# Experts chosen from capped exps, their weights computed beside the first products, and a last adjacency block in three parts

## What was changed

The last block's load and transposes go in a half and two quarters, and the order of VectorE's work on the last three blocks is written out anew. The last block's share of the column sum is a product of the centred rows with the reciprocal deviations as the right side, in place of normalised rows with ones. The bias of the logits is a product of its own, accumulated in the same bank. The first softmax is not divided out: as the experts' order is that of min(exp, sum * capacity / N), the two are chosen from these. The second softmax is over the values of the eight largest; the third uses powers on GpSimd. The remainder products (`low_part`) of the last two groups go behind the choice and the weights' split, and the weighting of `W2` has a semaphore of its own. `keep_busy` runs 10 and 24 products in place of 6 and 42. The addition of beta for the last four blocks is one operation at the end.

```diff
-    FILL, WARM = 6, 42
+    FILL, WARM = 10, 24
...
+    QP = QS // 4
...
-            sp.wait_ge(last_in, 16 * Q)
+            sp.wait_ge(last_in[1], 16 * Q)
             sp.wait_ge(turned, 2 * (T - SLOTS + 4))
             sp.dma_start(w1_all.rearrange("d (e f) -> d e f", e=E), W1.rearrange("e d f -> d e f"))\
...
             act.activation(xn_hi[:, (NF - 1) * FW:NF * FW], p_turn[(NF - 1) % 2][:, :], ACT.Copy).then_inc(xnt_copied, 1)
 
             act.wait_ge(exp_asked, 1)
-            act.activation(route[:, EXP_1, :], route[:, LOGITS, :], ACT.Exp, bias=route[:, NEG_MAX_1, 0:1],
+            act.activation(route[:, EXP_1, :], p_logit, ACT.Exp, bias=route[:, NEG_MAX_1, 0:1],
                            accum_out=route[:, SUM_1, 0:1]).then_inc(exp_done, 1)
             act.wait_ge(exp_asked, 2)
-            act.activation(route[:, EXP_2, :], route[:, SCALED, :], ACT.Exp, bias=route[:, NEG_MAX_2, 0:1],
-                           accum_out=route[:, SUM_2, 0:1]).then_inc(exp_done, 1)
-            act.wait_ge(exp_asked, 3)
-            act.activation(route[:, EXP_3, 0:TOPK], route[:, TOP, 0:TOPK], ACT.Exp, bias=route[:, NEG_MAX_3, 0:1],
-                           accum_out=route[:, SUM_3, 0:1]).then_inc(exp_done, 1)
+            act.activation(route[:, EXP_2, :], route[:, TOP, :], ACT.Exp, bias=route[:, NEG_MAX_2, 0:1],
+                           scale=route[:, INV_SUM_1, 0:1], accum_out=route[:, SUM_2, 0:1]).then_inc(exp_done, 1)
...
                 if i == LAST:
-                    for half, landed in enumerate((adj_in[s], last_in)):
-                        cols = slice(half * QS // 2, (half + 1) * QS // 2)
+                    for c0, c1, landed in ((0, 2 * QP, adj_in[s]), (2 * QP, 3 * QP, last_in[0]), (3 * QP, QS, last_in[1])):
                         for q in (0, 2, 1, 3):
...
+            pool.wait_ge(exp_done, 2)
+            pool.wait_ge(weigh, 2)
+            pool.tensor_tensor(route[:, INV_SUM_2, 0:1], route[:, SUM_2, 0:1], neg_one[:, :], ALU.pow).then_inc(weigh, 1)
+            pool.wait_ge(weigh, 3)
+            pool.tensor_scalar(route[:, BELOW_TOP, 0:TOPK], route[:, EXP_2, 0:TOPK], route[:, EXP_2, 0:1],
+                               route[:, INV_SUM_2, 0:1], ALU.subtract, ALU.mult).then_inc(weigh, 1)
+            pool.wait_ge(weigh, 4)
+            pool.tensor_tensor(route[:, EXP_3, 0:TOPK], e_const[:, :], route[:, BELOW_TOP, 0:TOPK], ALU.pow)\
+                .then_inc(top_exp_done, 1)
+            add_beta(T - TC, TC)
...
+            def turn_last(k):
+                dve.wait_ge(last_in[k], 16 * Q)
+                turn_columns(LAST, 2 * QP + k * QP, 3 * QP + k * QP)
...
+            def finish(i):
+                add_high(i)
+                add_low(i)
+                stats2(i)
...
+            turn(LAST, 0)
+            finish(T - 3)
+            normalise(T - 4)
+            aggregate_stats(T - 3)
+            add_high(T - 2)
+            turn_last(0)
+            add_low(T - 2)
+            stats2(T - 2)
+            turn_last(1)
+            normalise(T - 3)
+            aggregate_stats(T - 2)
             dve.wait_ge(chain, 4)
             dve.wait_ge(xnt_copied, NF - 1)
             link(dve.reduce_sum(row(REST_SUM, 1), col_sum[:, 0:NF - 1], AX.X))
-            link(dve.tensor_scalar(row(WR_REST), row(WR_MEAN), row(REST_SUM, 1), None, ALU.mult))
-            normalise(LAST)
+            dve.tensor_scalar(row(WR_REST), row(WR_MEAN), row(REST_SUM, 1), None, ALU.mult).then_inc(chain, 1)
+            links[0] += 1
+            finish(LAST)
+            aggregate_stats(LAST)
+            normalise(T - 2)
+            dve.wait_ge(stats2_done, T)
+            dve.tensor_scalar(x_last[:, :], x_res[:, LAST, :], mv2[:, LAST, 0:1], None, ALU.subtract)\
+               .then_inc(last_less_mean, 1)
+            dve.wait_ge(chain, links[0])
             dve.wait_ge(col_summed, 1)
             dve.scalar_tensor_tensor(row(WR_SUMS), row(WR_MEAN), p_col, row(WR_REST), ALU.mult, ALU.add).then_inc(wr_scaled, 1)
-            low_part(NF - 2)
+            normalise(LAST)
             dve.wait_ge(logits_done, 1)
-            link(dve.tensor_tensor(row(LOGITS), p_logit, br_all[:, :], ALU.add))
-
-            dve.reduce_max(row(NEG_MAX_1, 1), row(LOGITS), AX.X, negate=True).then_inc(exp_asked, 1)
-            low_part(NF - 1)
+            dve.reduce_max(row(NEG_MAX_1, 1), p_logit, AX.X, negate=True).then_inc(exp_asked, 1)
             dve.wait_ge(exp_done, 1)
-            link(dve.reciprocal(row(INV_SUM, 1), row(SUM_1, 1)))
-            link(dve.tensor_scalar(row(WEIGHTS_1), row(EXP_1), row(INV_SUM, 1), None, ALU.mult))
-
-            link(dve.reciprocal(row(INV_LOAD), row(WEIGHTS_1)))
-            link(dve.tensor_scalar(row(SCALE), row(INV_LOAD), CAPACITY / N, 1.0, ALU.mult, ALU.min))
-            link(dve.tensor_tensor(row(SCALED), row(WEIGHTS_1), row(SCALE), ALU.mult))
-            dve.reduce_max(row(NEG_MAX_2, 1), row(SCALED), AX.X, negate=True).then_inc(exp_asked, 1)
-            dve.wait_ge(exp_done, 2)
-            link(dve.reciprocal(row(INV_SUM, 1), row(SUM_2, 1)))
-            link(dve.tensor_scalar(row(WEIGHTS_2), row(EXP_2), row(INV_SUM, 1), None, ALU.mult))
-
-            link(dve.max(row(TOP), row(WEIGHTS_2)))
-            link(dve.max_index(top_idx[:, :], row(TOP), row(WEIGHTS_2)))
-            dve.tensor_scalar(row(NEG_MAX_3, 1), row(TOP, 1), -1.0, None, ALU.mult).then_inc(exp_asked, 1)
+
+            link(dve.scalar_tensor_tensor(row(CAPPED), row(SUM_1, 1).broadcast_to([P, E]), CAPACITY / N, row(EXP_1),
+                                          ALU.mult, ALU.min))
+            dve.max(row(TOP), row(CAPPED)).then_inc(chain, 1)
+            dve.reciprocal(row(INV_SUM_1, 1), row(SUM_1, 1)).then_inc(chain, 1)
+            links[0] += 2
+            dve.wait_ge(chain, links[0])
+            dve.max_index(top_idx[:, :], row(TOP), row(CAPPED)).then_inc(chain, 1)
+            links[0] += 1
+            dve.tensor_scalar(row(NEG_MAX_2, 1), row(TOP, 1), row(INV_SUM_1, 1), -1.0, ALU.mult, ALU.mult)\
+               .then_inc(exp_asked, 1)
+            dve.wait_ge(chain, links[0])
 
             dve.wait_ge(w1_in, 16)
             dve.wait_ge(b1_kept, 1)
...
+            low_part(NF - 2)
+            low_part(NF - 1)
+            dve.wait_ge(top_exp_done, 1)
+            link(dve.reduce_sum(row(SUM_3, 1), row(EXP_3, TOPK), AX.X))
+            link(dve.reciprocal(row(INV_SUM_3, 1), row(SUM_3, 1)))
+            link(dve.tensor_scalar(row(TOP_WEIGHTS, TOPK), row(EXP_3, TOPK), row(INV_SUM_3, 1), None, ALU.mult))
             dve.wait_ge(w2_in, 16)
...
+            w2.then_inc(w2_ready, 1)
...
+                    if i == LAST and t == 3 * T // 4:
+                        pe.wait_ge(turned, 2 * i + 3)
                     mm = pe.matmul(p_agg[i % 4], adj_t[i % TURNS][:, t // E4, :, t % E4], y_parts[:, t, :],
...
             def sum_up_last():
-                for j in range(TC):
+                for j in range(TC - 1):
                     pe.wait_ge(norm2_done, T - TC + j + 1)
-                    mm = pe.matmul(p_col, xs[:, T - TC + j, :], ones_col[:, :], start=(j == 0), stop=(j == TC - 1))
-                mm.then_inc(col_summed, 1)
+                    pe.matmul(p_col, xs[:, T - TC + j, :], ones_col[:, :], start=(j == 0), stop=False)
+                pe.wait_ge(last_less_mean, 1)
+                pe.wait_ge(rstd2_done, T)
+                pe.matmul(p_col, x_last[:, :], rstd2[:, LAST:T], start=False, stop=True).then_inc(col_summed, 1)
...
-                if i >= 4:
+                if 4 <= i < LAST:
                     turn_xn(i - 4)
-            for i in range(T - 4, T - 1):
-                turn_xn(i)
+                if i == LAST - 1:
+                    turn_xn(T - 5)
+            turn_xn(T - 4)
+            turn_xn(T - 3)
+            pe.matmul(p_logit, avg[:, :], br_all[:, :], start=True, stop=False)
             keep_busy(FILL)
+            turn_xn(T - 2)
             sum_up_last()
+            pe.wait_ge(wr_scaled, 1)
+            pe.matmul(p_logit, avg[:, :], route[:, WR_SUMS, :], start=False, stop=True).then_inc(logits_done, 1)
             turn_xn(LAST)
-            pe.wait_ge(wr_scaled, 1)
-            pe.matmul(p_logit, avg[:, :], route[:, WR_SUMS, :], start=True, stop=True).then_inc(logits_done, 1)
 
             keep_busy(WARM)
...
-            pe.wait_ge(sel_done, 1)
+            pe.wait_ge(w2_ready, 1)
             combine(0, 0)
```

More of the change, by code:

```diff
@@ L73, in gnn_moe_kernel @@
         ones_col = sb("ones_col", [P, 1])
+        neg_one = sb("neg_one", [P, 1])
+        e_const = sb("e_const", [P, TOPK])
+        x_last = sb("x_last", [P, D])
         col_sum = sb("col_sum", [P, NF])
@@ L84, in gnn_moe_kernel @@
         scale_32 = sb("scale_32", [P, 2])
-        (LOGITS, NEG_MAX_1, EXP_1, SUM_1, INV_SUM, WEIGHTS_1, WR_MEAN, INV_LOAD, SCALED, NEG_MAX_2, EXP_2, SUM_2,
-         WEIGHTS_2, TOP, NEG_MAX_3, EXP_3, SUM_3, SCALE, TOP_WEIGHTS, REST_SUM, WR_SUMS, WR_REST, UNREAD) = range(23)
```

(69 more changed lines are left out.)

## The computation

```python
# block 1: mean over neighbours, then one linear layer
n = layernorm(x)                                   # without gamma and beta
x = x + concat([adj @ n / adj.sum(1), n], 1) @ weight + bias

# block 2: mixture of experts, E = 8, two chosen, one choice for all rows
n = layernorm(x)
logits = mean(n, over rows) @ Wr + br              # 8 numbers
w = softmax(logits)
load = w * 4096
w = softmax(w * where(load > capacity, capacity / load, 1))   # capacity = 640
top_w, top_i = top_k(w, 2);  top_w = softmax(top_w)
y = sum over the two: top_w[k] * (gelu(n @ W1[top_i[k]] + b1) @ W2[top_i[k]] + b2)
x = x + layernorm(y + n) * gamma + beta
```

## Baseline

| what | value |
|---|---|
| time, median of 3 runs | 249.03 us (248.2 to 251.35) |
| the profiled execution: time, span | 248.33 us, 246.5 us |
| granted TensorE clock, mean over the span | 0.982 |
| TensorE, VectorE, GpSimd, ScalarE busy | 83%, 64%, 63%, 18% of the span |
| loads of adjacency blocks | 124 of 128 KB and 8 of 64 KB |
| TensorE busy from 174 to 180, 180 to 187, 187 to 195 us | 3.76, 6.59, 7.83 us |
| ScalarE copy of a turned group (`keep_high`), mean | 597 ns |
| VectorE remainder product (`low_part`), two near 182 us | 0.69, 0.68 us |

### Profiler output for the unedited kernel

The page is one execution under the profiler, slowest core; times in us unless marked ns, Lnnn a source line. Parts: engine busy times, 40 slices in busy tenths (PEclk is TensorE's granted clock), DMA queues, the critical chain, the costliest instruction groups (busy, mean ns, idle before and its releaser), DMA issues.

```text
span 246.5 us, 4522 instructions
## 1 busy us (share of the span) xinstructions
PE 205.2 (83%) x1567; PEld 175.7 (71%) x1567; DVE 157.7 (64%) x575; ACT 44.9 (18%) x96; POOL 155.8 (63%) x304
## 2 busy tenths in 40 slices
PE   1388984999999999998678886888789999999960
PEld 0366753888888888876566665666577999999950
DVE  0499996277687685664456446656566377667792
ACT  2135550000010000100100100100126444444400
POOL 8899999999999989657775321123230444444421
PEclk9999997999999999999999999999999999999995
DMA  7999999999999999999999999999490011111111
GB/s 183 228 118 107 105 105 105 106 104 108 104 106 104 107 105 108 105 104 103 107 104 106 104 105 108 104 104 92 141 288 1 3 39 43 40 40 43 41 53 49
DMA packets 27142, 24.23 MB, mean 98 GB/s; under 512 B 2784, under 2 KB 25456, under 8 KB 27120
## 3 DMA queue, kind: packets, MB, share of 16 engines
q0 software_dynamic: 19008, 16.79, 73.4%
q1 hardware_dynamic: 7264, 5.98, 8.6%
q10 hardware_dynamic: 848, 1.18, 1.7%
HBM read 72.17 MB, written 2.10 MB: 301 GB/s over the span
## 4 chain that ended last, share of the span: by engine, by line
DMA 37%; POOL 29%; PE 21%; DVE 6%; issue 5%; DVEq 1%; ACTq 0%; POOLq 0%; ACT 0%
DMA adj_home<-in_adj_dram 34%; POOL adj_home L313 14%; PE bank L716 10%; POOL x_res L342 4%; POOL rstd L327 3%; PE bank L698 3%; DMA x_res<-in_x_dram 3%; PE bank L699 3%; PE bank L701 3%; POOL rstd L353 3%; POOL x_res L357 2%; POOL adj_home L309 1%; POOL var L351 1%; DVE adj_home L588 1%; POOL rstd L325 1%
## 5 line engine op out<-in xcount | busy, mean ns | idle before, releaser
L648 PE MATMUL bank<-y_parts,turned_home 128*128 128x257 f16 x1024 | 120.5, 276 | 18.6 <-DVE turned_home L431 15.3
L648 PEld LDWEIGHTS bank<-y_parts,turned_home 128*128 128x128 fp8e4 x1024 | 100.0, 99 | 36.6 <-issue 17.2
L313 POOL DMA_DIRECT2D adj_home<-in_adj_dram x124 | 68.4, 565 | 0.2 <-issue 0.2
L431 DVE STREAM_TRANSPOSE turned_home<-adj_home 128x512 uint32<-128x512 uint32 x64 | 45.1, 704 | 34.9 <-DMA adj_home<-in_adj_dram 34.9
L351 POOL TENSOR_TENSOR var<-mv,eps_const 128x1 f32<-128x1 f32 x32 | 6.2, 194 | 44.6 <-DVE mv L470 44.6
L716 PEld LDWEIGHTS bank<-adj_home,turned_home 128*128 128x128 f32 x256 | 30.6, 192 | 1.1
L716 PE MATMUL bank<-adj_home,turned_home 128*128 128x128 f32 x256 | 30.7, 275 | 0.0
L256 ACT ACTIVATE xn_hi<-bank 128x512 fp32r<-128x512 f32 x7 | 4.2, 597 | 136.0 <-PE bank L657 136.0
L288 ACT ACTIVATE turned_home<-bank,b_sel 128x512 f32<-128x512 f32 x32 | 21.3, 689 | 24.4 <-PE bank L701 23.3
L629 PE MATMUL bank<-wg,xs 128*128 128x256 f32 x64 | 18.1, 433 | 4.2 <-DVE x_res L442 2.7
L353 POOL TENSOR_TENSOR rstd<-var,neg_half 128x1 f32<-128x1 f32 x32 | 17.8, 557 | 2.5
(11 more groups left out here) (98 smaller groups left out, 224.1 us busy)
## 6 DMA issues: line engine op xcount, KB each, us to landing
adj_home<-in_adj_dram POOLq DMA_DIRECT2D x124, 128.0 KB, 28.5
out_dram<-adj_home SPq DMA_DIRECT2D x32, 64.0 KB
x_res<-in_x_dram SPq DMA_DIRECT2D x4, 256.0 KB, 5.4
x_res<-in_x_dram ACTq DMA_DIRECT2D x4, 256.0 KB, 8.3
adj_home<-in_L_ffn_W_dram SPq DMA_DIRECT2D x1, 1024.0 KB, 5.7
adj_home<-in_adj_dram POOLq DMA_DIRECT2D x8, 64.0 KB, 42.0
adj_home<-in_L_ffn_b_dram SPq DMA_DIRECT2D x1, 512.0 KB, 9.0
wg<-in_L_gnn_weight_dram ACTq DMA_DIRECT2D x1, 128.0 KB, 3.7
```

What stands on the lines that cost most here:

```text
L313: pool.dma_start(adj_8[s][L * q:L * q + L, :, :], adj_v[i // E4, i % E4, q]).then_inc(adj_in[s], 16)
L431: dve.transpose(adj_t[i % TURNS][:, 4 * k:4 * k + 4, :, :].rearrange("p b r e -> p b (r e)").bitcast(U32) .rearrange("p b (m c) -> p m b c ...
L648: mm = pe.matmul(p_agg[i % 4], adj_t[i % TURNS][:, t // E4, :, t % E4], y_parts[:, t, :], start=(t == 0), stop=(t == T - 1))
```

## On the chip

Change in run time: -0.97%.

The changed kernel took 245.96 us (median of 10 runs, 244.51 to 246.56) against 248.49 us before (10 runs): ratio 0.9903, 95% interval 0.988 to 0.9927, so 2.5 us faster. The ratios leave out the runs of the kernel before that fell into a slower state of the chip (1 of 10 here, 2 of 25 and 2 of 17 in the experiments); without them its medians are 248.35, 248.27 and 248.24 us. The profiled execution was the fastest of its ten: 244.51 us with a span of 242.7 us, against 248.33 and 246.5 before. Its trace shows 3.8 us, more than the medians; the experiments deal with that difference.

A forecast was written before the change was run, and what follows sets the result against it. Nothing bound by throughput, but a serial chain from the last adjacency block's landing to the first hidden product: 1.5 + 0.4 + 0.5 − 0.7 + 1.6 = 3.3 us, from 249.0 to 245.7 us, range 243.8 to 248.2.

The forecast's parts named there:

- the shorter choice of the experts: From exponential to first weight cast: choosing from capped exps drops operations, 3.74 us becomes about 2.1, 1.6 saved.
- The term for the last block: From the last adjacency block's landing to its reciprocal: the reciprocal comes at about 176.4 instead of 177.86, 1.5 us earlier.
- the forecast's two steps: Last block: 8 rather than 16 products behind the landing save about 1.0 us; VectorE doing earlier blocks while waiting makes 1.5.
- The column sum and the bias: Before the first maximum: last normalising off the path, 0.4 us; bias into the accumulated product and remainder product removed, 0.5.
- The exposed exponential: First exponential: waits for ScalarE's copy of the last group, no longer hides behind a remainder product; 0.7 us given back.
- The stage behind the choice: TensorE stage after the first weight cast: expected to shift as it is.
- The smaller pieces: Last block's load: its smaller pieces may land later; no size given, only widens the range.
- The strongest way to the other side: After 24 fill products instead of 42: clock halved for half of the next 8 us adds 3.9 us, ending at 249.8.
- The slack of the weights: Beside the first hidden products: weights are made there with over 1 us of slack.

## Looking back

### Why the prediction was right, and where its sum came from

The forecast of 245.7 us lies 0.26 us below the measured 245.96, closer than its parts deserve: the gain was forecast as 3.3 us and measured as 2.5, and it was taken off 249.03, a median of three runs, where ten have 248.49. These two errors, 0.8 and 0.5 us, cancel for the most part, and that is luck. The mechanism, a serial chain that is shortened while the stage behind it only moves, was right; the sizes of its terms were not.

**The main cause is the shorter choice of the experts.** From VectorE's first operation after the exponential to the first weight cast the traces have 3.74 us before and 1.73 after, and with the old choice put back into the changed kernel 3.75. That kernel took 247.74 us against 245.71, 2.03 us more, so the whole stretch reaches the end. Of the 2.4 to 2.7 us that the kernel gained in two comparisons of ten runs each, this is 2.0. The prediction had 1.6 for it, by dropping two divisions, a second exponential and three scalings: right mechanism, under-sized by 0.4.

**The term for the last block rested on one late landing.** The prediction gave it 1.5 us: 1.0 because the quarter transposes leave 8 rather than 16 products behind the last landing, the rest because VectorE finishes the blocks before while it waits. The stretch in question runs from the first transpose of block 30, the last but one, to the reciprocal of the last block's degree. In the trace that the prediction rested on it took 9.67 us; after the change it is 8.46 and 8.47. What held the reciprocal in that first trace was VectorE's leftover work on blocks 29 and 30, as the last products had ended 0.35 us before it started; so fewer products alone would have gained nothing there, and the new order had to come with them. With the new order and the halves put back, and the last half again landing 6.6 us after block 30, the stretch took 9.39: 0.28 us for the order and 0.93 for the quarters, not far from the forecast's two steps.

But a second trace of the unaltered kernel before has 8.36. There the last half landed 5.2 us after block 30 instead of 6.6, the two blocks' products run one behind the other (3.76 us each), and they and VectorE's leftover work end within 0.05 us of each other. So the term is 1.2 us when the last landing is late and about −0.1 when it is not. What the new parts do is to make the stretch independent of that landing: 8.46 to 8.47 in four traces with the three parts, whose last pieces landed 5.4, 5.4, 6.7 and 6.8 us after block 30. The path there does not start at the last landing, as the prediction had it, but at block 30's, and goes through two blocks of products. In the new order the quarters are needed: VectorE reaches the last transpose only after the work on the blocks before, and with the halves back in it the kernel took 246.80 us, 1.09 more, although the intervals of the two ratios (0.9903 to 0.9966 and 0.9869 to 0.9926) overlap.

**The column sum and the bias**, with the remainder product that left the path, were given 0.9 us; from the last reciprocal to the first maximum the traces have 4.46 and 4.49 before and 3.79 after: 0.7.

**The exposed exponential** was forecast as 0.7 us given back, as ScalarE copies the last group first. It is 0.42: 0.67 us from the maximum to the next operation before, 1.09 after. The order was read rightly; the cost was put too high by 0.3.

**The stage behind the choice moves as it is**: 59.33 us before, 59.35 after.

With a prompt last landing and the clock at full speed the stretch from block 30's first transpose to the first hidden product shrinks by 2.01 + 0.70 − 0.42 − 0.11 = 2.18 us (17.69 to 15.51; the 17.69 is the second trace's 18.66 less the 0.97 us by which a slow fill held it); with a late landing, as in the first trace of before, by 18.98 − 15.51 = 3.47. The predicted 3.3 us is the second case, the measured 2.4 to 2.7 us lie between the two. That a mixture of executions makes the medians is argued from eight traces, four with a late last landing; how often either comes in the timed runs was not measured, nor was the shorter fill tried alone in the kernel before, so its share in the medians is open. The 3.8 us between the first two traces are 3.47 us plus 0.35 us by which block 30 happened to land earlier; a second trace of the changed kernel had it 1.2 us later and the same chain.

**The smaller pieces** of the last load had been left unpriced and used to widen the range. Alone, in the kernel before, they gave 248.55 us against 248.50: nothing that shows, within an interval of about 0.9 us to either side.

**The strongest way to the other side**, a granted clock that falls because the fill is shorter and halves the speed of the hidden products, was wrong in its place (and its own sum, 245.7 + 3.9, is 249.6 and not 249.8). The clock did fall, in four of eight traces, but with 42 fill products as with 24 and 12, and inside the fill rather than in the hidden products. Its cost is that slow fill holds the first useful product: 0.97 us in the kernel before (42 products in 6.46 instead of 4.84 us) and as much in the changed kernel with the last block in halves (24 in 4.47 instead of 2.84 us). With 12 products nothing was held, but the 245.41 us (6 runs) can't be told from 245.71. Whether a still shorter fill pays stays open.

**The slack of the weights** was put at over 1 us and is 0.4: in the first trace of the changed kernel the weighted `W2` is ready at 188.54 us, and its first product starts at 188.91, directly behind the hidden products. It costs nothing, but only just; why it is small stands below.

### What to carry to other kernels

Before pricing a wait on a transfer, take a second trace of the same kernel: a landing that varies by 1.4 us can make a fix look worth 1.2 us that gains nothing in the next execution. A serial chain of short dependent operations can be priced from a timeline, operation by operation (here 1.6 us forecast, 2.0 measured), and shortening it by algebra, comparing capped exponentials and not normalised weights, is the gain that arrived whole. Before crediting fewer products behind a transfer, look whether another engine's leftover work ends later than they do. Products that only keep TensorE busy are safest when they end before the useful work is due even at the lower clock; that a slow fill costs time is seen here in two traces, while no median shows that a shorter one gains.

### What the hardware showed that was not expected

**The clock differs between executions of the same code.** With identical instructions the fill ran at 1.00 in one trace of the kernel before and at 0.50 for 3 us in the other (181 to 184 us). The Trainium skill, "TensorE: Matmul & The Clock Gate", section "What's actually happening", describes two levels of which the lower is the default and activity releases the upper, and calls the number of slow products at a kernel's start run-variable. These traces agree on the levels, 1.00 and 0.50, and show that slow products in the middle of a kernel differ from run to run too.

**A two-element copy took 1.25 us.** VectorE copies the second expert's biases, 128x2 numbers, in 0.16 us in the kernel before. After the change GpSimd adds beta to the last four blocks at that moment. VectorE, in the second trace of the changed kernel:

```profile
185.96 1.25 DVE L594 COPY b_sel<-b_all 128x2 f32 x1
```

GpSimd in the same trace:

```profile
185.88 1.31 POOL L363 TENSOR_TENSOR x_res<-x_res,beta_all 128x512 f32<-128x512 f32 x1
```

The copy starts 0.08 us after GpSimd's addition and ends with it; in the run with the old choice, where the addition came earlier, it took 0.16 us again. The Trainium skill, "SBUF — State Buffer", section "SBUF: two separate sides", says that GpSimd and a VectorE operation in a two-port mode, or one with two inputs in SBUF, share a pair of ports which whichever starts first holds for its whole instruction. The rows of the long addition agree, though none shows in which mode the copy ran; beside GpSimd's short operations nothing of the kind is seen. In the same trace as above the first expert's copy lay inside one of them and took 0.16 us; GpSimd first, then VectorE:

```profile
184.53 0.58 POOL L379 TENSOR_SCALAR route<-route 128x2 f32<-128x2 f32 x1
```

```profile
184.75 0.16 DVE L594 COPY b_sel<-b_all 128x2 f32 x1
```

The long copy is what ate 1.1 us of the slack of the weights.

**The last landing has two places.** SyncE issues the load of the experts' weights when the last piece has landed: 5.2, 5.4, 5.4 and 5.4 us after block 30's first transpose in four traces, 6.6, 6.6, 6.7 and 6.8 in the other four, with halves and with quarters on both sides. What decides between the two was not found.
